# Plane scales as a tensor-tensor product, weight splits on GpSimd, three q/k tiles by way of GpSimd, and new orders in a two-layer graph attention kernel

### Which function is being tuned?

```python
def _L0_gnn_ref(x, adjacency_mask, Wq, Wk, Wv, Wo, bo):
    ...
    q = split_heads(x @ Wq)
    k = split_heads(x @ Wk)
    v = split_heads(x @ Wv)
    sim = jnp.einsum('bhid,bhjd->bhij', q, k) * scale
    ...
    sim = jnp.where(adjacency_mask[:, None, :, :], sim, neg)
    attn = jax.nn.softmax(sim, axis=-1)
    out = jnp.einsum('bhij,bhjd->bhid', attn, v)
    ...
    return out @ Wo + bo
...
    x = _layernorm(x + _L0_gnn_ref(x, adj, L0_gnn_Wq, L0_gnn_Wk, L0_gnn_Wv, L0_gnn_Wo, L0_gnn_bo), axis=-1)
    x = _layernorm(x + _L1_gnn_ref(x, adj, L1_gnn_gamma, L1_gnn_beta, L1_gnn_w_qkv, L1_gnn_w_out, L1_gnn_b_out), axis=-1)
    return x
```

### Which lines change?

The product of the reciprocal sums with PLANE is a tensor_tensor with a constant tile instead of a tensor_scalar. The tiles that go by way of GpSimd are now q and k of layer 0 and the second k tile of layer 1 (q and k of that pair before). Of the eight weights, q0, k0 and v0 are split by ScalarE and VectorE at the start; o0, q1, k1, v1 and o1 are split by GpSimd in later steps, and v1 and o1 get tiles of their own. The scale of v1's columns is made from the exponent by integer-like arithmetic without a reciprocal of 128x512, in a later step, and is taken back in the rows of o1 instead of at every attention output of layer 1. TensorE runs 5 products of the identity at the start and 5 after the first transpose, whose result nobody reads. All five orders and the bank assignment are new; the store of a graph is one step later.

```diff
+WARM = 5
...
-    ("xt", -1), ("scores", 1, 0, -3), ("proj", 1, 5, -3), ("proj", 1, 3, -3), ("scores", 1, 1, -3),
-    ("proj", 0, 1, -1), ("pv", 1, 1, -4), ("pv", 0, 0, -2), ("pv", 0, 1, -2), ("pv", 1, 2, -4),
-    ("scores", 1, 2, -3), ("wo", 0, -2), ("proj", 0, 0, -1), ("proj", 1, 4, -3), ("scores", 1, 3, -3),
-    ("pv", 1, 3, -4), ("proj", 0, 2, -1), ("ht", -2), ("scores", 0, 0, -1), ("wo", 1, -4), ("scores", 0, 1, -1),
-    ("proj", 1, 1, -2), ("proj", 1, 0, -2), ("proj", 1, 2, -2), ("pv", 1, 0, -3),
+    ("xt", -1), ("scores", 0, 1, -2), ("proj", 1, 1, -3), ("proj", 1, 0, -3), ("pv", 1, 0, -4), ("proj", 1, 3, -3),
+    ("scores", 1, 0, -3), ("proj", 1, 2, -3), ("proj", 0, 1, -1), ("scores", 1, 1, -3), ("proj", 0, 0, -1),
+    ("pv", 1, 1, -4), ("pv", 0, 0, -2), ("scores", 1, 2, -3), ("pv", 0, 1, -2), ("proj", 1, 5, -3), ("wo", 0, -2),
+    ("pv", 1, 2, -4), ("proj", 0, 2, -1), ("scores", 1, 3, -3), ("pv", 1, 3, -4), ("proj", 1, 4, -3),
+    ("scores", 0, 0, -1), ("ht", -2), ("wo", 1, -4),
...
-    ("p1", 0, 1, 0, -2), ("xt_hi", -1), ("exp", 0, 1, 1, -2), ("exp", 1, 3, 1, -4), ("p1", 0, 1, 1, -2),
...
-    ("ot_hi", 1, 0, -4), ("proj_hi", 1, 5, -3), ("p1", 1, 3, 1, -4), ("exp", 1, 0, 0, -3), ("raw", 1, 3, -3),
...
-    ("raw", 1, 2, -2),
...
+    ("raw", 1, 3, -3), ("exp", 0, 1, 1, -2), ("exp", 1, 3, 0, -4), ("p1", 0, 1, 1, -2), ("proj_hi", 1, 2, -3),
+    ("raw", 0, 1, -1), ("exp", 1, 3, 1, -4), ("p1", 1, 3, 0, -4), ("p1", 1, 3, 1, -4), ("ot_hi", 1, 1, -4),
+    ("raw", 0, 0, -1), ("exp", 1, 0, 0, -3), ("ot_hi", 0, 0, -2), ("exp", 1, 0, 1, -3), ("ot_hi", 0, 1, -2),
...
-    ("proj_hi", 1, 2, -3), ("proj_lo", 1, 2, -3), ("v3", 0, 2, -2), ("mask", 1, -2), ("proj_hi", 1, 3, -3),
-    ("proj_lo", 1, 3, -3), ("x1", -3), ("rstd", 1, -5), ("bias", 1, -4), ("mask", 0, -1), ("out", -5),
-    ("rstd", 0, -2), ("h", -2), ("bias", 0, -1), ("diag", -2), ("h_hi", -2), ("h_lo", -2), ("v2", 0, 2, -1),
+    ("out", -6), ("proj_hi", 1, 3, -3), ("v2", 0, 2, -2), ("bias", 0, -2), ("v3", 0, 2, -2), ("proj_lo", 1, 3, -3),
+    ("x1", -3), ("mask", 0, -1), ("bias", 1, -3), ("proj_hi", 0, 1, -1), ("proj_lo", 0, 1, -1),
+    ("proj_hi", 0, 0, -1), ("proj_lo", 0, 0, -1), ("rstd", 1, -5), ("mask", 1, -2), ("rstd", 0, -2), ("h", -2),
+    ("diag", -2), ("h_hi", -2), ("h_lo", -2),
...
-SPLITS = {FIRST: ("q0", "k0", "v0"), FIRST + 1: ("o0", "q1", "k1", "v1", "o1")}
-W_NAMES = SPLITS[FIRST] + SPLITS[FIRST + 1]
+LATER = max(FIRST, *(-user[-1] for user in PE_ORDER if user[:3] == ("scores", 0, 0))) + 1
+SPLITS = {FIRST + 1: ("o0", "q1", "k1")}
+SPLITS[LATER] = SPLITS.get(LATER, ()) + ("v1",)
+SPLITS[LATER + 1] = ("o1",)
+FIRST_NAMES, LATER_NAMES = ("q0", "k0", "v0"), ("o0", "q1", "k1", "v1", "o1")
+W_NAMES = FIRST_NAMES + LATER_NAMES
...
-                 "v1": turned[1][0][:].rearrange("p a c k d i -> p (a c k d i)").bitcast(f32).rearrange(
-                     "p (c n) -> p c n", c=CH),
-                 "o1": turned[1][1][:].rearrange("p a c k d i -> p (a c k d i)").bitcast(f32).rearrange(
-                     "p (c n) -> p c n", n=DIM)}
+                 "v1": sb("w_raw_v1", [P, CH, INNER[1]])[:],
+                 "o1": sb("w_raw_o1", [P, PAIRS[1], DIM])[:]}
...
+            def warm():
+
+                for _ in range(WARM):
+                    nc.tensor.matmul(e_ps[0][:, 0:P], ident[:], ident[:], start=True, stop=True)
...
-                    turn_scale()
+                    bound_columns()
...
+            warm()
...
-                if layer and g == 0:
-                    act.wait_ge(v_back_done, 1)
                 nc.scalar.activation(ot_hi[layer][:, pair, :], bank_of("pv", layer, pair)[:, 0:NODES], ACT.Copy,
-                                     scale=v_back[:, pair:pair + 1] if layer else 1.0 / PLANE).then_inc(ot_hi_done[layer], 1)
+                                     scale=1.0 / PLANE).then_inc(ot_hi_done[layer], 1)
...
+            def bounds_out():
+                dve.wait_ge(bound_done, 1)
+                nc.vector.tensor_scalar(v_scale[:], e_ps[0][:], 1e-30, None, ALU.max).then_inc(bound_out, 1)
+
             def scale_columns():
 
-                dve.wait_ge(bound_done, 1)
-                nc.vector.tensor_scalar(v_scale[:], s_ps[0][:], 1e-30, None, ALU.max).then_inc(bound_power, 1)
-                dve.wait_ge(bound_power, 1)
+                dve.wait_ge(bound_out, 1)
                 nc.vector.tensor_scalar(v_scale[:].bitcast(i32), v_scale[:].bitcast(i32), 0x7F800000, None,
                                         ALU.bitwise_and).then_inc(bound_power, 1)
-                dve.wait_ge(bound_power, 2)
-                nc.vector.reciprocal(v_scale[:], v_scale[:]).then_inc(bound_power, 1)
-                dve.wait_ge(bound_power, 3)
-                nc.vector.tensor_scalar(v_scale[:], v_scale[:], PLANE / 2, None, ALU.mult).then_inc(v_scale_done, 1)
+                dve.wait_ge(bound_power, 1)
+                nc.vector.tensor_scalar(v_scale[:].bitcast(i32), v_scale[:].bitcast(i32), -1.0, float(268 << 23),
+                                        ALU.mult, ALU.add).then_inc(v_scale_done, 1)
                 dve.wait_ge(v_scale_done, 1)
                 for c in range(CH):
                     o = nc.vector.tensor_tensor(w_raw["v1"][:, c, :], w_raw["v1"][:, c, :], v_scale[:], ALU.mult)
                 o.then_inc(w_scaled, 1)
 
-            def unscale_columns():
-                dve.wait_ge(scale_turned, 1)
-                nc.vector.reciprocal(v_back[:], e_ps[0][:].rearrange("p (a d) -> p a d", d=P)[:, :, 0]).then_inc(back_recip, 1)
-                dve.wait_ge(back_recip, 1)
-                nc.vector.tensor_scalar(v_back[:], v_back[:], 1.0 / PLANE, None, ALU.mult).then_inc(v_back_done, 1)
+            def unscale_rows():
+
+                dve.wait_ge(scale_turned, 16 * PAIRS[1])
+                nc.vector.reciprocal(v_back[:], v_column[:]).then_inc(v_back_done, 1)
+                dve.wait_ge(v_back_done, 1)
+                dve.wait_ge(w_loaded["o1"], 16)
+                for c in range(PAIRS[1]):
+                    o = nc.vector.tensor_scalar(w_raw["o1"][:, c, :], w_raw["o1"][:, c, :], v_back[:, c:c + 1], None, ALU.mult)
+                o.then_inc(w_scaled, 1)
...
+                if (layer, pair, hh, g) == (0, 0, 0, 0):
+                    dve.wait_ge(plane_done, 1)
+                nc.vector.tensor_tensor(scales[layer][pair][:, hh, :], rsums[layer][pair][:, hh, :], plane[:],
                                         ALU.mult).then_inc(scale_done[layer], 1)
...
+            split_weight("q0")
+            split_weight("k0")
...
+                if t == LATER:
+                    scale_columns()
+                if t == LATER + 1:
+                    unscale_rows()
...
+            def split_weight(n):
+                if n in ("v1", "o1"):
+                    pool.wait_ge(w_scaled, ("v1", "o1").index(n) + 1)
+                else:
+                    pool.wait_ge(w_loaded[n], 16)
+                nc.gpsimd.tensor_copy(w_hi[n][:], w_raw[n]).then_inc(later_hi_done, 1)
+                pool.wait_ge(later_hi_done, LATER_NAMES.index(n) + 1)
+                nc.gpsimd.tensor_tensor(w_lo[n][:], w_raw[n], w_hi[n][:].bitcast(f32), ALU.subtract).then_inc(later_lo_done, 1)
```

More of the change, by code:

```diff
@@ L32 @@
+    ("scores", 0, 0, -1), ("ht", -2), ("wo", 1, -4),
 )
 ACT_ORDER = (
-    ("p1", 0, 1, 0, -2), ("xt_hi", -1), ("exp", 0, 1, 1, -2), ("exp", 1, 3, 1, -4), ("p1", 0, 1, 1, -2),
-    ("ot_hi", 1, 0, -4), ("proj_hi", 1, 5, -3), ("p1", 1, 3, 1, -4), ("exp", 1, 0, 0, -3), ("raw", 1, 3, -3),
-    ("proj_hi", 0, 1, -1), ("exp", 1, 0, 1, -3), ("ot_hi", 1, 1, -4), ("ot_hi", 0, 0, -2), ("p1", 1, 0, 0, -3),
-    ("ot_hi", 0, 1, -2), ("p1", 1, 0, 1, -3), ("ot_hi", 1, 2, -4), ("exp", 1, 1, 0, -3), ("exp", 1, 1, 1, -3),
@@ L39 @@
[L39 to L42, removed]
-    ("raw", 1, 2, -2),
+    ("p1", 0, 0, 0, -2), ("xt_hi", -1), ("p1", 1, 2, 1, -4), ("exp", 0, 0, 1, -2), ("proj_hi", 1, 1, -3),
@@ new lines @@
+    ("exp", 0, 1, 0, -2), ("proj_hi", 1, 0, -3), ("p1", 0, 0, 1, -2), ("ot_hi", 1, 0, -4), ("p1", 0, 1, 0, -2),
+    ("raw", 1, 3, -3), ("exp", 0, 1, 1, -2), ("exp", 1, 3, 0, -4), ("p1", 0, 1, 1, -2), ("proj_hi", 1, 2, -3),
+    ("raw", 0, 1, -1), ("exp", 1, 3, 1, -4), ("p1", 1, 3, 0, -4), ("p1", 1, 3, 1, -4), ("ot_hi", 1, 1, -4),
+    ("raw", 0, 0, -1), ("exp", 1, 0, 0, -3), ("ot_hi", 0, 0, -2), ("exp", 1, 0, 1, -3), ("ot_hi", 0, 1, -2),
+    ("p1", 1, 0, 0, -3), ("p1", 1, 0, 1, -3), ("proj_hi", 1, 5, -3), ("exp", 1, 1, 0, -3), ("exp", 1, 1, 1, -3),
@@ L44 @@
+    ("ot_hi", 1, 2, -4), ("p1", 1, 1, 0, -3), ("proj_hi", 0, 2, -1), ("p1", 1, 1, 1, -3), ("exp", 1, 2, 0, -3),
+    ("ot_hi", 1, 3, -4), ("proj_hi", 1, 4, -3), ("p1", 1, 2, 0, -3), ("ht_f", -2), ("exp", 0, 0, 0, -1),
+    ("exp", 1, 2, 1, -3),
 )
 DVE_ORDER = (
-    ("p2", 1, 3, 0, -4), ("p2", 0, 1, 0, -2), ("max", 1, 0, 0, -3), ("recip", 0, 1, 1, -2), ("scale", 0, 1, 1, -2),
-    ("max", 1, 0, 1, -3), ("recip", 1, 3, 1, -4), ("xt_lo", -1), ("scale", 1, 3, 1, -4), ("p2", 0, 1, 1, -2),
```

(112 more changed lines are left out.)

### What did one profiled run look like?

How to read it: one execution, slowest core, us unless ns; L and a number is a source line. 1 busy time by engine, 2 the same in 40 slices (tenths; PEclk the granted TensorE clock), 3 DMA queues, 4 the chain that set the end, 5 groups by cost and what they waited for, 6 DMA issues and landing times.

```text
span 1055.3 us, 31014 instructions
## 1 busy us (share of the span) xinstructions
PE 979.6 (93%) x9606; PEld 864.8 (82%) x9606; DVE 998.5 (95%) x3862; ACT 943.9 (89%) x2889; POOL 577.6 (55%) x904
## 2 busy tenths in 40 slices
PE   4499999999999999999999999999999999999874
PEld 3488888888888888888888888888888888888764
DVE  6589999999999999999999999999999999999973
ACT  3489999999999999999999999999999999999972
POOL 1245555665555666555556655555665555566532
PEclk9699999999999999999999999999999999999997
DMA  5346676776767677666667866676686776667643
GB/s 154 53 73 109 117 123 119 121 141 122 114 124 124 122 121 139 113 121 120 128 116 123 141 119 119 121 126 117 121 140 123 115 127 120 119 121 130 118 92 71
DMA packets 435043, 124.99 MB, mean 118 GB/s; under 512 B 415936, under 2 KB 434112, under 8 KB 434880
## 3 DMA queue, kind: packets, MB, share of 16 engines
q1 hardware_dynamic: 434880, 123.00, 65.4%
HBM read 13.90 MB, written 8.39 MB: 21 GB/s over the span
## 4 chain that ended last, share of the span: by engine, by line
DVE 61%; PE 15%; ACT 14%; issue 9%; DMA 1%; POOL 0%; ACTq 0%; SPq 0%; DVEq 0%; POOLq 0%
DVE probs L646 17%; DVE planes L666 17%; ACT planes L525 6%; DVE ot_lo L673 5%; ACT bank L514 5%; PE bank L337 4%; DVE scales L659 3%; DVE v L621 3%; PE bank L339 3%; PE bank L338 3%; PE bank L378 3%; PE bank L354 2%; DVE rsums L654 2%; DVE x_in L682 2%; DVE xt_lo L611 2%
## 5 line engine op out<-in xcount | busy, mean ns | idle before, releaser
L514 ACT ACTIVATE bank<-probs,negmax 128x256 f32<-128x256 f32 x768 | 367.5, 482 | 16.9 <-DVE negmax L646 13.0
L525 ACT ACTIVATE planes<-bank,scales 128x256 f16<-128x256 f32 x768 | 320.4, 476 | 41.7 <-DVE scales L659 39.4
L666 DVE SCALAR_TENSOR_TENSOR planes<-bank,scales,planes 128x256 f16<-128x256 f32 x768 | 330.3, 474 | 7.3 <-ACT planes L525 4.4
L646 DVE CUSTOM_DVE_ANT_0 probs<-bank,mask 128x256 f32<-128x256 f32 x768 | 287.2, 413 | 6.0 <-PE bank L354 5.7
L378 PE MATMUL bank<-turned,v 128*64 128x256 f16 x2816 | 180.3, 276 | 15.2 <-issue 10.5
L378 PEld LDWEIGHTS bank<-turned,v 128*64 128x64 f16 (+1 forms) x2816 | 146.6, 110 | 37.0 <-issue 25.8
L514 ACT ACTIVATION_READ_ACCUMULATOR bank<-probs,negmax 128x1 f32 x768 | 154.0, 201 | 0.0
L354 PE MATMUL bank<-k_hi,q_hi 64*128 64x256 f32 x768 | 131.3, 328 | 16.4 <-DVE negmax L646 9.5
L337 PE MATMUL bank<-xt_hi,w_hi_k 128*128 128x256 f32 x384 | 115.8, 302 | 10.6 <-DVE xt_lo L611 10.6
L337 PE MATMUL bank<-w_hi_o,ot_hi 128*128 128x256 f32 x384 | 116.0, 302 | 9.7 <-DVE ot_lo L673 7.1
L354 PEld LDWEIGHTS bank<-k_hi,q_hi 64*128 64x128 f32 x768 | 77.5, 185 | 57.6 <-issue 47.8
(11 more groups left out here) (98 smaller groups left out, 2685.0 us busy)
## 6 DMA issues: line engine op xcount, KB each, us to landing
x_in<-in_x SPq DMA_DIRECT2D x32, 256.0 KB, 3.1
out<-x SPq DMA_DIRECT2D x32, 256.0 KB, 2.3
turned<-planes SPq DMA_TRANSPOSE x384, 3.3
adj_in<-in_adj SPq DMA_DIRECT2D x32, 64.0 KB, 2.6
probs<-in_L_gnn_w_qkv SPq DMA_DIRECT2D x2, 512.0 KB, 7.8
turned<-in_L_gnn_w_qkv SPq DMA_DIRECT2D x1, 512.0 KB, 4.6
turned<-in_L_gnn_w_out SPq DMA_DIRECT2D x1, 512.0 KB, 9.1
probs<-in_L_gnn_Wq SPq DMA_DIRECT2D x1, 256.0 KB, 3.2
```

The lines of the kernel that those rows point to most:

```text
L514: e = nc.scalar.activation(e_bank(layer, pair, hh)[:, ic * NODES:(ic + 1) * NODES], probs[layer][pair % 2][:, hh, ic, :], ACT.Exp, bias=ne ...
L525: a = nc.scalar.activation(planes[layer][pair % 2][:, hh, ic, 0, :], e_bank(layer, pair, hh)[:, ic * NODES:(ic + 1) * NODES], ACT.Copy, sc ...
L646: m = nc.vector.tensor_tensor_reduce(out=probs[layer][pair % 2][:, hh, ic, :], in0=s_ps[hh][:, ic * NODES:(ic + 1) * NODES], in1=mask[laye ...
L666: o = nc.vector.scalar_tensor_tensor(planes[layer][i][:, hh, ic, 1, :], e_bank(layer, pair, hh)[:, ic * NODES:(ic + 1) * NODES], scales[la ...
```

### How fast was the old version?

| quantity | before |
|---|---|
| time, median of 3 runs | 1064.0 us |
| the profiled execution: time, span | 1057.38 us, 1055.3 us |
| mean granted TensorE clock | 0.979 of full speed |
| TensorE busy | 979.6 us (93%) |
| VectorE busy | 998.5 us (95%) |
| ScalarE busy | 943.9 us (89%) |
| GpSimd busy | 577.6 us (55%) |
| GpSimd, one cast of 128x512 (q_hi from copied) | 618 ns, 32 times |

### What happened to the run time?

Change in run time: +2.8%.

The kernel after takes 1091.43 us (median of 4 runs, 1090.73 to 1092.42), the kernel before 1063.07 us beside it: 1.0285 times as long, 95% interval 1.0262 to 1.0308. It is 28 us slower. The profiled execution has a span of 1090.7 us against 1055.3: the traces lie 35 us apart and not 28, because the traced execution of the kernel before (1057.38 us) was quicker than its median.

A forecast was written before the change was run, and what follows sets the result against it. VectorE sets the pace at about 31 us a graph; relieved, it yields to TensorE at about 30.4. About 20 us over 30 graphs and 6 from the fill: 1064 - 20 - 6 = 1038 us, between 1020 and 1056.

The forecast's parts named there:

- 1.0 us a graph from the scales: VectorE's 12 plane scales a graph: the tensor-tensor form drops 0.083 us of waiting each, 1.0 us.
- The third tile: One more q/k tile through GpSimd: takes a 0.68 us subtraction from VectorE, gives GpSimd about 1.9 us a graph.
- VectorE at 29.2 us a graph, TensorE the limit at about 30.4: Steady graphs: VectorE falls to some 29.2 us, TensorE takes over at about 30.4; gain 0.5 to 0.8 us a graph.
- Six us from the fill: Fill: 3.35 us reciprocal of column bounds gone, later splits on GpSimd, warm matmuls; 6 us saved.
- The way to a slower kernel that was named: Layer-0 q and k wait for ScalarE, then GpSimd; TensorE stands 1 us a graph for scores: 1080 us; slower 0.07.

### Why was the prediction wrong?

**The main cause of the measured outcome.** The product that makes the plane scales, 128x2 on VectorE with its operands in SBUF, waits until the GpSimd instruction under way has ended, and the change made it stand beside GpSimd work more often and longer. Its mean went from 238 to 372 ns, over 384 instructions 51 us more. With the product replaced by a reciprocal of the same operand, which leaves the factor out, so that the results differ, and which doesn't wait (156 ns each), the kernel after fell from 1091.4 to 1040.9 us and the kernel before from 1061.6 to 1037.1. So waiting costs the one 50.5 us and the other 24.5; the difference, 26, is nearly all of the 28 to 30 us by which the change made the kernel slower. The rest, 3.8 us, remains without any waiting of this product.

**The term that failed: 1.0 us a graph from the scales.** The prediction took the excess of the tensor_scalar over the reciprocal (238 against 155 ns) for a wait that a tensor-tensor product would not have. The excess is a wait, but on GpSimd, and both forms have it: with the tensor-tensor form alone put into the kernel before, 234 ns and 1059.8 us (0.9985 of before, 0.9961 to 1.0008); with the tensor_scalar form put back into the kernel after, 383 ns and 1092.6 us. The mean hid it. The shortest, median and longest of the kernel before, 144, 159 and 786 ns, say that most scales are short and some wait, and the timeline beside GpSimd's says for what: in the kernel after all 188 long scales end within 0.1 us of the end of a GpSimd instruction. The Trainium skill states both cases, in "SBUF — State Buffer", section "Who interferes with whom": VectorE and GpSimd share a pair of ports to SBUF; a VectorE instruction with two SBUF inputs contends for it with a GpSimd instruction that reads SBUF; a tensor_scalar can contend when it runs in a two-port mode; and whoever has the pair keeps it for the whole instruction. The traces agree: long scales end with GpSimd's instruction (513.80 against 513.78 us), while the reciprocal, with one input (140 to 168 ns), and the ot_lo products that read a PSUM bank (401 to 425 ns) keep their length. That the tensor_scalar runs in such a mode is seen here only by its waiting.

**The third tile: a saving that costs more than it saves.** Its 0.68 us a graph did leave VectorE, and the 1.9 us did fit on GpSimd, busy 19.7 of 31. But that work was counted as free for VectorE. It is not: 21.7 of the 83.8 us of waiting ended with its subtraction, and with the tile taken back a scale beside the k subtraction ahead of it was also free, 31 us less in all. Taken back, with the subtraction well placed, the scales' mean fell to 289 ns and the time to 1076.5 us, 15 less. The other 16 us above the kernel before lie with the rest of the change; there the scales still wait 52.5 us, 21 of them beside the subtraction for the input of layer 1 and 18 beside the bias, which is where the new orders put them. How much of this is due to which order was not tried.

**VectorE at 29.2 us a graph, TensorE the limit at about 30.4.** The first did not happen: a graph took 31.97 us with VectorE busy about 98% of it. The second holds as far as it can be seen: without the waiting the kernel after runs at 30.28 us a graph, TensorE busy all the time. The kernel before reached 30.05 with the same reciprocal in it, so the 30.4 was too high for it. Most of that is a reading: 30.4 was the busy time in a stretch of 31.00 us, while a graph took 30.78, so that TensorE was busy 30.15 us for each graph. Without the waiting it was busy 29.86 for each; what made it busy 0.3 longer for the same products was not looked for.

**Six us from the fill.** In size it was low: the fourth graph began 10.5 us earlier. But the part behind the last graph's start became 11.3 us longer, which the prediction did not count, and the two cancel. The waiting is not what lengthens the end: with the reciprocal in both kernels it is still 10.7 us longer (107.0 against 96.2). Which of the new steps at the start brought the 10.5, and which change lengthens the end, was not tried.

**The way to a slower kernel that was named** gave 16 us, of 28 measured, and the wrong cause. TensorE was to stand for layer 0's scores behind GpSimd's chain; ahead of its scores it stood 4.1 us in all, less than the 16.4 before. It stood for the output products, 32.8 us against 9.7, and that was VectorE's lateness: 3.2 without the waiting. GpSimd's extra work slowed VectorE itself; of TensorE's 4.1 us ahead of the scores 4.0 were for VectorE and none for GpSimd.

### What carries over to other kernels?

Work moved from VectorE to GpSimd is not off VectorE if VectorE runs small products on SBUF operands: one that starts well inside a GpSimd instruction waits for its end. In the kernel after this held for all 157 scales that started more than 0.125 us behind GpSimd's start and had at least 0.19 us of it ahead; an instruction of 0.16 us took up to 1.27. Look at the minimum, median and maximum of a short instruction, not at its mean, and where they differ, lay its timeline beside GpSimd's. Where the pace hangs on VectorE, first look for a form that doesn't wait. Here the reciprocal of one SBUF operand and products with one operand in PSUM kept their length, a tensor_scalar of one SBUF operand did not. In the kernel before, the form that doesn't wait was worth 24.5 us; it left the factor out, so this is what there is to gain, and a form that keeps the factor was not built. Or let the small instruction and GpSimd's work not meet.

### What did the hardware show that was not expected?

The waiting goes both ways. At the start of the kernel after, VectorE's absolute values of v1 took 2.32 us (1.22 before) beside a GpSimd subtraction that ended at 11.70, and GpSimd's next cast, 0.61 us elsewhere, took 1.61 beside the rest of them:

```profile
10.41 1.29 POOL L802 TENSOR_TENSOR k_lo<-copied,k_hi 128x512 fp32r<-128x512 f32 x1
10.46 2.32 DVE L595 SCALAR_TENSOR_TENSOR w_hi_v<-w_raw_v 128x1024 fp32r<-128x1024 f32 x1 [1.79 <-DMA w_raw_v<-in_L_gnn_w_qkv]
11.64 1.61 POOL L796 CAST q_hi<-copied 128x512 fp32r<-128x512 f32 x1
```

And a small instruction can come first. In each of 30 graphs a scale started 0.02 us behind the record of the power of 128x4 (the reciprocal deviation) and had its usual length; VectorE, then GpSimd, kernel after:

```profile
520.55 0.15 DVE L683 TENSOR_TENSOR scales<-rsums,plane 128x2 f32<-128x2 f32 x1
```

```profile
520.54 1.06 POOL L834 TENSOR_TENSOR rstd<-var_eps,minus_half 128x4 f32<-128x4 f32 x1
```

The same pair with the reciprocal in place of the product:

```profile
524.93 0.15 DVE L683 RECIPROCAL scales<-rsums 128x2 f32<-128x2 f32 x1
```

```profile
524.91 1.02 POOL L834 TENSOR_TENSOR rstd<-var_eps,minus_half 128x4 f32<-128x4 f32 x1
```

The power took 1.058 us (median of the 30) beside the product and 1.023 beside the reciprocal. So it looks as if here GpSimd waited for VectorE, by 0.03 us. This fits the issue order as what decides who blocks, as the Trainium skill has it ("SBUF — State Buffer", section "Who interferes with whom"), if the start of a record is not yet the moment at which the ports are taken; that moment is in no trace. The starts alone do not tell who comes first: in the kernel after, 31 scales that started 0.015 to 0.09 us behind GpSimd's addition of the bias to x_in all waited for its end.
